# The last attention step's denominators, division and half sums moved from the attention block into the gates' block, with the expert weights loaded from ScalarE's queue

## The chip, the core and the metric

The kernel runs on one core of a Trainium2 chip. The metric is the device time in microseconds (us) of one execution, taken as the median over runs. The engines of the core are TensorE (PE in the profile), VectorE (DVE), ScalarE (ACT), GpSimd (POOL) and SyncE (SP); DMA transfers are issued by SyncE or ScalarE and run on 16 DMA engines that the queues share.

## What is computed

The input is (4, 64, 56, 56): four images of 64 channels and 3136 pixels. Three stages follow one another: a local attention by 7x7 windows with group norm, an attention over all pixels with gates, and a mixture of eight experts with the two best per token. Cut to the two stages at whose seam the change lies:

```python
# second stage, on t = tokens (4, 3136, 64), x = layernorm(t)
scores = a[:, :, None] + b[:, None, :] + einsum("bif,bjf->bij", x * wc, x)
attn = softmax(scores, axis=2) @ x
cat = concatenate([x, attn], -1)
z = tanh(cat @ z_w.T + z_b); r = sigmoid(cat @ r_w.T + r_b); f = sigmoid(cat @ f_w.T + f_b)
t = t + r * x + f * z
# third stage, on x = layernorm(t)
top_w, top_i = top_k(x @ Wg + bg, 2); top_w = softmax(top_w)
out = sum over e of w_dense[:, e] * (gelu(x @ W1[e] + b1[e]) @ W2[e] + b2[e])
t = t + out
```

## The kernel before

The program is a row of blocks. In a block each engine has an instruction stream of its own, the streams are ordered by semaphores, and at a block's end every engine waits for all others before the next block opens. There are four blocks: the preparation (line 113), the first stage (line 366), the attention (line 918) and `gates_and_experts` (line 1572).

**Tiling.** The images stand in pairs on the 128 partitions (64 channels each, `PAIRS` = 2), and the pixels are cut into `NCH` = 7 chunks of `CH` = 448 columns. The attention does 28 steps, one per image and chunk of queries (`B * NCH`). For each step TensorE computes scores for all keys, ScalarE takes their exponentials, and TensorE sums them against the values into `ps_a`. The values carry a column of ones, so row `C - 1` of each half of `ps_a` is a part of the softmax's denominator. Half of the keys is summed into partitions 0 to 63, the other half into 64 to 127.

**How a step is finished.** With n the number of the step:

1. ScalarE's `block_out(n)` (line 1194) copies `ps_a` to `stage`, a part of the tile `attn`.
2. SyncE's `denominators(n)` gathers the two denominator rows into `halves` as 16 x 28 (line 963), and moves the half of the sums that stands on the other partitions to `moved_half` (line 966).
3. VectorE's `invert(n)` adds the two and takes the reciprocal (lines 1350 and 1352).
4. SyncE stores it to DRAM as `rden_dram` (line 969), waits for it, and loads it back spread over 128 partitions (line 973).
5. GpSimd's `finish(n)` adds the two half sums (line 1010) and multiplies by the reciprocals (line 1014), and raises `divided`.

For steps 0 to 26 this runs beside the next steps. For step 27 nothing runs beside it, and the block ends after it.

**The gates' block.** SyncE first loads `ffn` (expert weights and constants, line 1575) and the second pair of `t1` into `tres` (line 1576). TensorE works on gates in steps of three (z, r, f), a step being one chunk of one pair: `gate_input` (line 1613) multiplies the normed input, `gate_sums` (line 1625) adds the attention's part, ScalarE's `tanh` (line 1805) reads the bank, and VectorE's `residual_of_gates` (lines 1903 to 1906) joins the three. An order written out by hand (`for i in range(FRONT)`) lays nine gate steps beside the second layer norm of the first pair: `turn` on TensorE from step 3 on, `turn_out` on ScalarE (a copy, line 1815, and a square, line 1818, which is written over the first pair's part of `attn`, where `stage` lies), `variance` and `normalize` on VectorE, `root` on GpSimd. ScalarE reads `ffn` first in its step 4 (line 1849). The last gate steps of the second pair, among them the one that reads the last chunk of the fourth image, are laid beside the experts much later. GpSimd starts its block by clearing `wt` (line 2103).

After that 28 units follow, one per image and chunk, in which TensorE computes the hidden layers (line 1748) and the outputs (line 1725) of the eight experts.

Of the kernel before, what the change touches and what calls it, by code (L numbers as in the profile page):

```python
# [14 lines left out]
ALU = mybir.AluOpType  # L15
# [4 lines left out]
B, C, H, W = 4, 64, 56, 56  # L20
# [685 lines left out]
def attention(nc, tok, tres, xa, xhat, xT, xs, vh, vl, wa, attn, early_added, last_in, t1_dram, in_t, rden_dram):  # L706
# [12 lines left out]
    with ExitStack() as ctx:  # L719
# [198 lines left out]
        with nc.Block() as block:  # L918
            @block.sync
            def _(sp):  # L920
# [56 lines left out]
                for i in range(B * NCH):  # L977
# [5 lines left out]
                    if i == (B - 1) * NCH:  # L983

                        sp.wait_ge(score_done, 2 * NCH * SL)
                        sp.dma_start(tres[:, 0, :], t1_dram[0]).then_inc(in_t[0], 16)
                for i in range(B * NCH - 2, B * NCH):
                    denominators(*divmod(i, NCH), i)
                sp.wait_ge(top_in, 32 * (B * NCH + B))
                sp.wait_ge(rden_in, 16 * B * NCH)  # L990

            @block.gpsimd
            def _(pool):
                pool.memset(mhalf[:, :], -0.5).then_inc(mhalf_set, 1)
                pool.memset(ones_row[:, :], 1.0).then_inc(ones_set, 1)
                pool.wait_ge(mhalf_set, 1)
                for t in range(PAIRS):
                    for g in range(NG):
                        w = group_rows(g)
                        rows = slice(2 * GROUP * g, min(2 * NT, 2 * GROUP * (g + 1)))  # L1000
                        pool.wait_ge(var_done, t * NG + g + 1)
                        pool.tensor_tensor(rstd[0:w, t, rows], var[0:w, t, rows], mhalf[0:w, rows],
                                           ALU.pow).then_inc(rstd_done, 1)

                def finish(m, k, n, par):

                    at = attn[sum_rows(m), 2 * (m // 2) + 1, columns_of(k)]
                    pool.wait_ge(divided, n + 2)
                    pool.wait_ge(half_in, (n + 1) * 16)
                    pool.tensor_tensor(at, stage[sum_rows(m), par, :], moved_half[sum_rows(m), par, :],  # L1010
                                       ALU.add).then_inc(halves_added, 1)
                    pool.wait_ge(rden_in, (n + 1) * 16)
                    pool.wait_ge(halves_added, n + 1)
                    pool.tensor_tensor(at, at, rden[sum_rows(m), :], ALU.mult).then_inc(divided, 1)

                pool.memset(mhalf[:, 0:1], -0.5).then_inc(divided, 1)
                pool.memset(mhalf[:, 1:2], -0.5).then_inc(divided, 1)
                for n in range(B * NCH):
                    finish(*divmod(n, NCH), n, n % 2)

            @block.tensor
# [243 lines left out]
            def _(v):  # L1265
# [119 lines left out]
                    if b < B - 1:  # L1385
                        query_rest(b + 1, q, i + NCH, ps_m[:, PROJECT_BANK, 0:CH])
                plain_steps(body)
                last = B * NCH - 1
                invert(last)


def gates_and_experts(nc, tok, ffn_c, wa, xhat, xT, attn, tres, in_t, t1_dram, out):

# [5 lines left out]
    with ExitStack() as ctx:  # L1401
        def sb(name, shape, dt=F32):
            return ctx.enter_context(nc.sbuf_tensor(name, shape, dt))
# [28 lines left out]
        part = sb("ge_part", [128, EP, CH])  # L1432
        total = sb("ge_total", [128, 2, CH])
        spread16 = sb("ge_spread16", [128, 2 * EP * 128], F16)
        ps = ctx.enter_context(nc.psum_tensor("ge_ps", [128, 8, BANK], F32))


# [88 lines left out]
        res_done = sem("ge_res_done")  # L1526
        sent = sem("ge_sent")

        W_TURNS = [((SECOND_AT + 5 + (g + 2) // 4, 2 * ((g + 2) % 4)), g) for g in range(NG)]

        def mat(name, i=0, n=128):
# [40 lines left out]
        with nc.Block() as block:  # L1572
            @block.sync
            def _(sp):
                sp.dma_start(ffn[:, :], ffn_c).then_inc(ffn_in, 16)
                sp.dma_start(tres[:, 1, :], t1_dram[1]).then_inc(in_t[1], 16)
                def stack(t, p):

                    sp.wait_ge(split, t * NG + (4 if p == 0 else NG))
                    at = cut(p)  # L1580
                    for i in range(2):
                        part_i = slice(64 * i, 64 * i + 64)
                        sp.dma_start(own16[t][0:64, i, at], hi[t][part_i, at]).then_inc(stacked[t][p], 16)
                        sp.dma_start(own16[t][64:128, i, at], lo[t][part_i, at]).then_inc(stacked[t][p], 16)

                for p in range(2):
                    stack(0, p)

                def body(b, k, u, before):
                    if (b, k) == (1, NCH - 2):  # L1590

                        for p in range(2):
                            stack(1, p)
                    sp.wait_ge(res_done, u + 1)
                    i = b % 2
                    sp.dma_start(bass.AP(tensor=out.tensor, offset=b * C * PIX + k * CH, ap=[[PIX, C], [1, CH]]),
                                 tres[64 * i:64 * i + 64, b // 2, columns_of(k)]).then_inc(sent, 16)
                units(sp, body)
                sp.wait_ge(sent, 16 * UNITS)

            @block.tensor
            def _(pe):
# [15 lines left out]
                def gate_sums(n):  # L1618

                    (t, k), j = divmod(n // 3, NCH), n % 3  # L1620
                    pe.wait_ge(input_done, n + 1)
                    for i in range(2):
                        part = slice(64 * i, 64 * i + 64)
                        other = slice(64 - 64 * i, 128 - 64 * i)
                        ins = pe.matmul(gate_bank(n)[part, 0:CH], wa[other, j * C:(j + 1) * C],  # L1625
                                        attn[other, 2 * t + 1, columns_of(k)], start=False, stop=True,
                                        tile_position=(64 - 64 * i, 64 * i))
                    ins.then_inc(gate_done, 1)
# [166 lines left out]
            def _(act):  # L1795
# [13 lines left out]
                def turn_out(t, g):  # L1809
# [5 lines left out]
                    act.copy(xT[0:w, t, here, :].rearrange("p n c -> p (n c)"), bank)  # L1815
                    if g == NG - 1:
                        act.wait_ge(var_done, t * NG + 1)
                    act.activation(squares(t, g).rearrange("p n c -> p (n c)"), bank,
                                   ACT.Square).then_inc(turned_out, 1)

# [12 lines left out]
                def weights_half(t, g):  # L1833
                    at, n = tokens_of(g)
                    act.wait_ge(w_turned, t * NG + g + 1)
                    act.copy(wt[0:16, t, at:at + n], side[0:16, 0:n]).then_inc(w_half, 1)

                act.wait_ge(dve, 1)
                for i in range(FRONT):
                    if i < PLAIN:  # L1840
# [48 lines left out]
            def _(v):  # L1889
# [94 lines left out]
                link(v.tensor_scalar(hb[:, :], tok[:, a:a + 2], 0.5, None, ALU.mult))  # L1984

                v.memset(lg[:, :, :], 0.0)
                for i in range(FRONT):
                    if i > BACK_D:
                        lower(i - BACK_D - 1)
# [15 lines left out]
                second_expert()  # L2005
                weights(0)
                v.wait_ge(wt_zero, 2)
                residual_of_gates(1, 0)
                weights_out(0, 0)

# [63 lines left out]
            def _(pool):  # L2074
# [27 lines left out]
                pool.memset(mhalf[:, :], -0.5).then_inc(wt_zero, 1)  # L2102
                pool.memset(wt[:, :, :].rearrange("p t n -> p (t n)").bitcast(F32), 0.0).then_inc(wt_zero, 1)
                pool.wait_ge(wt_zero, 2)
                for g in range(NG):
                    root(0, g)

# [72 lines left out]
def build(nc, x, conv_c, tok_c, ffn_c, out):  # L2180
# [4 lines left out]
    with ExitStack() as whole:  # L2185
        def sb(name, shape):
            return whole.enter_context(nc.sbuf_tensor(name, shape, F32))
# [22 lines left out]
        with nc.sbuf_tensor("attn", [128, B, PIX], F32) as attn:  # L2210
            with nc.sbuf_tensor("vh", [128, B, PIX], F16) as vh, nc.sbuf_tensor("vl", [128, B, PIX], F16) as vl:
# [1 line left out]
                xs = tres.rearrange("p t n -> p (t n)").bitcast(F16).rearrange("p (b n) -> p b n", b=B)  # L2213
                attention(nc, tok, tres, xhat, xhat, xT, xs, vh, vl, wa, attn, early_added, last_in, t1_dram,
                          in_t, rden_dram)
            gates_and_experts(nc, tok, ffn_c, wa, xhat, xT, attn, tres, in_t, t1_dram, out)


def conv_constants(w):
# [67 lines left out]
```

## Time and profile before

| | |
|---|---|
| median of 3 runs | 1950.81 us (1948.31 to 1952.43) |
| the profiled execution | 1950.62 us |
| its span | 1948.7 us |
| TensorE busy | 1691.5 us (87%) |
| VectorE busy | 1200.2 us (62%) |
| ScalarE busy | 1176.5 us (60%) |
| GpSimd busy | 696.9 us (36%) |

Times in the profile count from the start of the span. A row of a timeline gives the start, the duration (of all instructions merged in it), the engine, the line of the kernel, the operation with the tile written and those read, and how many; the bracket says how long the engine sat idle before and who ended that. SPq and ACTq are the DMA issues of SyncE and ScalarE. PEclk is TensorE's granted clock as a share of 2.4 GHz, so 0.50 is 1.2 GHz.

### The profile page before, as it was taken

How to read it: one execution, taken by the hardware profiler on the slowest of the kernel's cores; microseconds unless marked ns; L12 is line 12 of the kernel's file. 1: busy time of each engine (PE TensorE's matmuls, PEld its weight loads, DVE VectorE, ACT ScalarE, POOL GpSimd, SP SyncE). 2: the span in 40 equal slices, each digit the busy share in tenths (PEclk: the TensorE clock that was granted, in tenths of full speed). 3: DMA queues.
4: the chain of work that ended last, by engine and by line, in shares of the span. 5: the costliest groups of instructions: out<-in, count | busy, mean ns of one | idle time of the engine just before them, and what ended most of it. 6: DMA issues, size and time to landing. Idle time of an engine off the chain costs nothing. (4 is left out here: it accounts for less than half of the span.)

```text
span 1948.7 us, 33831 instructions
## 1 busy us (share of the span) xinstructions
PE 1691.5 (87%) x13143; PEld 622.7 (32%) x13143; DVE 1200.2 (62%) x1798; ACT 1176.5 (60%) x1605; POOL 696.9 (36%) x401
## 2 busy tenths in 40 slices
PE   4468778778765789999999999999897999999998
PEld 1011111111112434443433443344353334433333
DVE  3139999999985666666666666566265435453333
ACT  2799989989942445444444454444464556565664
POOL 0798978978856310000000000000130214332222
PEclk9799999999987689999999999999987999999999
DMA  2121211211221210000000000100121000010000
GB/s 98 82 101 48 84 37 48 84 44 41 84 95 70 87 34 16 16 15 15 16 16 13 14 15 16 46 15 16 22 79 32 8 5 8 8 41 8 8 10 9
DMA packets 27712, 73.27 MB, mean 38 GB/s; under 512 B 6968, under 2 KB 16184, under 8 KB 26160
## 3 DMA queue, kind: packets, MB, share of 16 engines
q1 hardware_dynamic: 27424, 70.31, 11.3%
q8 instruction: 100, 1.64, 0.4%
q10 hardware_dynamic: 144, 0.96, 0.1%
q14 instruction: 44, 0.36, 0.1%
HBM read 47.84 MB, written 13.62 MB: 32 GB/s over the span
## 5 line engine op out<-in xcount | busy, mean ns | idle before, releaser
L1362 DVE TENSOR_REDUCE at_mpart<-at_ps_m 128x1 f32<-128x384 f32 (+3 forms) x800 | 396.1, 556 | 167.8 <-PE at_ps_m L1072 167.3
L1215 ACT ACTIVATE at_prob<-at_ps_s 128x896 f32<-128x896 f32 x336 | 305.0, 917 | 317.3 <-PE at_ps_s L1090 309.4
L411 POOL TENSOR_TENSOR cm_diff<-front 128x1792 f32<-128x1792 f32 x98 | 320.5, 3274 | 68.9 <-POOLq L113 38.8
L477 DVE TENSOR_TENSOR cm_prod<-cm_ps_ev,win 128x1792 f32<-128x1792 f32 x168 | 333.0, 2018 | 5.3 <-ACT cm_ps_ev L531 1.3
L1881 ACT ACTIVATE ge_hid<-ge_ps,ffn 128x448 f32<-128x448 f32 x448 | 249.7, 634 | 122.1 <-PE ge_ps L1748 122.1
L1111 PE MATMUL at_ps_a<-at_prob,win 128*64 128x448 f32 x1344 | 292.0, 555 | 0.0
L1090 PE MATMUL at_ps_s<-vh,front 64*128 64x448 f16 x1344 | 253.6, 353 | 13.8 <-ACT at_prob L1215 7.8
L1090 PE MATMUL at_ps_s<-vl,front 64*128 64x448 f16 x1344 | 253.1, 352 | 0.0
L642 PE MATMUL cm_ps_acc<-cm_prod,cst 128*32 128x504 f32 x1456 | 197.4, 616 | 60.2 <-DVE cm_prod L477 26.9
L1010 POOL TENSOR_TENSOR attn<-attn 64x448 f32<-64x448 f32 x28 | 31.6, 1127 | 502.1 <-DMA attn<-attn 502.1
L1725 PE MATMUL ge_ps<-ge_hid,ffn 128*64 128x448 f32 x896 | 194.1, 554 | 0.5 <-DVE ge_part L2059 0.4
L517 ACT ACTIVATE cm_hid<-cm_ps_hid,cst 128x1792 f32<-128x1792 f32 x98 | 171.0, 1744 | 0.0
L1072 PE MATMUL at_ps_m<-front,vh 64*128 64x384 f16 (+3 forms) x800 | 161.6, 341 | 10.5 <-DVE at_mpart L1362 9.2
L1748 PE MATMUL ge_ps<-attn,w1h 128*128 128x448 f16 (+1 forms) x448 | 160.5, 358 | 0.0
L1748 PE MATMUL ge_ps<-attn,w1l 128*128 128x448 f16 (+1 forms) x448 | 159.1, 355 | 0.0
L510 ACT ACTIVATE cm_diff<-cm_diff 128x1792 f32<-128x1792 f32 x98 | 147.8, 1508 | 13.7 <-POOL cm_diff L411 13.7
L2052 DVE COPY ge_wide<-ge_ps 128x448 f32<-128x448 f32 x112 | 69.9, 624 | 134.5 <-PE ge_ps L1738 134.1
L596 PE MATMUL cm_ps_hid<-cm_diff,cst 32*32 32x448 f32 x2744 | 102.5, 554 | 55.6 <-ACT cm_hid L517 37.8
L418 POOL TENSOR_TENSOR cm_lg<-cm_lg,cm_topb 128x448 f32<-128x448 f32 x98 | 112.2, 1151 | 48.0 <-DVE cm_topb L465 48.0
L2059 DVE SCALAR_TENSOR_TENSOR ge_part<-ge_ps,ffn,ge_wide 128x448 f32<-128x448 f32 x112 | 76.4, 682 | 77.2 <-PE ge_ps L1725 75.6
L1111 PEld LDWEIGHTS at_ps_a<-at_prob,win 128*64 128x64 f32 x1344 | 82.2, 137 | 124.9 <-issue 95.3
L2116 POOL TENSOR_TENSOR ge_total<-ge_part 128x448 f32<-128x448 f32 x28 | 32.0, 1144 | 245.7 <-DVE ge_part L2059 245.7
(228 smaller groups left out, 1964.2 us busy)
## 6 DMA issues: line engine op xcount, KB each, us to landing
win<-x_dram SPq DMA_DIRECT2D x28, 868.0 KB
at_rden<-rden_dram SPq DMA_DIRECT2D x28, 224.0 KB, 3.3
x_dram<-win SPq DMA_DIRECT2D x4, 962.0 KB
conv_out<-cm_cout SPq DMA_DIRECT2D x28, 112.0 KB, 3.9
win<-x SPq DMA_DIRECT2D x2, 1568.0 KB, 13.3
t_dram<-front SPq DMA_DIRECT2D x2, 1568.0 KB, 7.3
attn<-attn SPq DMA_DIRECT2D x28, 112.0 KB, 2.3
front<-t_dram SPq DMA_DIRECT2D x2, 1568.0 KB, 9.2
```

The lines of the kernel that those rows point to most:

```text
L411: pool.tensor_tensor(diff[:, s % ND, 0:n, :].rearrange("p n (r c) -> p n r c", c=W), a.rearrange("p n (r c) -> p n r c", c=W), b, ALU.subt ...
L477: v.tensor_tensor(halves_of(s)[:, hs, :, 0:CH].rearrange("p s (r c) -> p s r c", c=W), ev.rearrange("p s (r c) -> p s r c", c=W), window_o ...
L517: act.activation(hid[0:n, s % 2, :, :], ps_hid[0:n, :, 0:CH], ACT.Relu, bias=vec("t2")[0:n]).then_inc(hrelu_done, 1)
L642: ins = pe.matmul(ps_acc[32 * r:32 * r + 32, hs, 0:CH + EXT], mat("tap_in", 32), halves_of(s)[:, hs, r, :], start=(k == 0), stop=(k == STE ...
L1072: pe.matmul(ps_m[0:w, j % RB, 0:n], queries, xs[rows, b, kb * KEYS:kb * KEYS + n], start=True, stop=True, tile_position=(64 * half, 0)).th ...
L1090: ins = pe.matmul(bank[:, a, :], xs[rows, m, at:at + TT], half[rows, m, columns_of(k)], start=(part + h == 0), stop=(part + h == 2), tile_ ...
L1111: ins = pe.matmul(ps_a[64 * a:64 * a + 64, at], xT[:, m // 2, key, 64 * i:64 * i + 64], moving, start=(s == 0), stop=(s == SL - 1), tile_p ...
L1215: act.activation(prob_of(s)[0:w, 0:a, :], ps_s[0:w, (s + 1 - par) % 2, 0:a, 0:CH], ACT.Exp).then_inc(exp_done, 1)
L1362: v.tensor_reduce(mpart[0:w, a, part:part + 1], ps_m[0:w, j % RB, 0:rough_columns(e)], AX.X, ALU.max).then_inc(rough_max, 1)
L1725: ins = pe.matmul(out_bank(b, k, ep)[64 * a:64 * a + 64, 0:CH], mat("w2", n, C), hid[:, j % NHB, :], start=(h == 0), stop=(h == 1), tile_p ...
L1748: ins = pe.matmul(hidden_bank(j)[:, 0:CH], w[:, n * 128:(n + 1) * 128], own16[b // 2][:, b % 2, columns_of(k)], start=(h == 0), stop=(h == 1))
L1881: act.activation(hid[:, j % NHB, :], hidden_bank(j)[:, 0:CH], ACT.Gelu, bias=mat("b1", n, 1)).then_inc(gelu_done, 1)
```

## The change

The finishing of step 27 after ScalarE's copy is taken out of the attention block and put into the gates' block. SyncE starts that block with the gathers and the moved half, waits for VectorE's reciprocal, stores it, waits, loads it spread, and then issues the second pair's `t1` load. VectorE does the sum and the reciprocal after its two small setup instructions and ahead of its loop. GpSimd adds the halves and multiplies after clearing `wt` and ahead of its first root. The tile `wide`, used otherwise in the experts' units, holds the spread reciprocals; `halves` and `den` get small tiles of their own. Three waits for `divided` are added: on TensorE ahead of the gate sum that reads the last chunk, on ScalarE ahead of the first square over `stage`, on VectorE ahead of the first residual of the second pair. The `ffn` load is issued by ScalarE as its first instruction of the block.

```diff
-                for i in range(B * NCH - 2, B * NCH):
-                    denominators(*divmod(i, NCH), i)
+                denominators(B - 1, NCH - 2, B * NCH - 2)
                 sp.wait_ge(top_in, 32 * (B * NCH + B))
-                sp.wait_ge(rden_in, 16 * B * NCH)
+                sp.wait_ge(rden_in, 16 * (B * NCH - 1))
...
-                for n in range(B * NCH):
+                for n in range(B * NCH - 1):
                     finish(*divmod(n, NCH), n, n % 2)
...
                 plain_steps(body)
-                last = B * NCH - 1
-                invert(last)
...
+        DP, DN = 16, CH // 16
+        halves = sb("ge_halves", [DP, 2, DN])
+        den = sb("ge_den", [DP, DN])
+        rden = wide
...
             def _(sp):
-                sp.dma_start(ffn[:, :], ffn_c).then_inc(ffn_in, 16)
+                for a in range(2):
+                    sp.dma_start(halves[:, a, :], stage[64 * a + C - 1:64 * a + C, :]
+                                 .rearrange("p (a n) -> p a n", n=DN)).then_inc(gathered, 16)
+                sp.dma_start(moved_half[kept_rows, :], stage[moved_rows, :]).then_inc(half_in, 16)
+                sp.wait_ge(inverted, 1)
+                sp.dma_start(rden_dram.rearrange("o (a n) -> (o a) n", n=DN), den[:, :]).then_inc(rden_sent, 16)
+                sp.wait_ge(rden_sent, 16)
+                sp.dma_start(rden[:, :], rden_dram.broadcast_to([128, CH])).then_inc(rden_in, 16)
                 sp.dma_start(tres[:, 1, :], t1_dram[1]).then_inc(in_t[1], 16)
...
                     pe.wait_ge(input_done, n + 1)
+                    if (t, k, j) == (PAIRS - 1, NCH - 1, 0):
+                        pe.wait_ge(divided, 1)
...
+                    if (t, g) == (0, 0):
+                        act.wait_ge(divided, 1)
                     act.activation(squares(t, g).rearrange("p n c -> p (n c)"), bank,
                                    ACT.Square).then_inc(turned_out, 1)
...
+                act.dma_start(ffn[:, :], ffn_c).then_inc(ffn_in, 16)
                 act.wait_ge(dve, 1)
...
                 v.memset(lg[:, :, :], 0.0)
+                v.wait_ge(gathered, 32)
+                link(v.tensor_tensor(den[:, :], halves[:, 0, :], halves[:, 1, :], ALU.add))
+                v.reciprocal(den[:, :], den[:, :]).then_inc(inverted, 1)
...
                 v.wait_ge(wt_zero, 2)
+                v.wait_ge(divided, 1)
                 residual_of_gates(1, 0)
...
                 pool.wait_ge(wt_zero, 2)
+                at = attn[kept_rows, B - 1, columns_of(NCH - 1)]
+                pool.wait_ge(half_in, 16)
+                pool.tensor_tensor(at, stage[kept_rows, :], moved_half[kept_rows, :], ALU.add).then_inc(halves_added, 1)
+                pool.wait_ge(rden_in, 16)
+                pool.wait_ge(halves_added, 1)
+                pool.tensor_tensor(at, at, rden[kept_rows, :], ALU.mult).then_inc(divided, 1)
                 for g in range(NG):
                     root(0, g)
```

## Rows read from the trace of the kernel before

**Rows 1.** The page: busy times, and the granted clock in 40 slices.

```profile
PE 1691.5 (87%) x13143; PEld 622.7 (32%) x13143; DVE 1200.2 (62%) x1798; ACT 1176.5 (60%) x1605; POOL 696.9 (36%) x401
PEclk9799999999987689999999999999987999999999
```

**Rows 2.** The chain that ended last, at the seam: start, us, what.

```profile
1414.82 0.04 issue
1414.86 2.50 PE ge_ps L1613 x6
```

**Rows 3.** Timeline of all engines from 1404 to 1415: the seam.

```profile
1404.76 0.56 PE L1111 MATMUL at_ps_a<-at_prob_last,win 128*64 128x224 f32 x4
...
1405.37 0.53 ACT L1194 COPY attn<-at_ps_a 128x448 f32<-128x448 f32 x1 [1.05 <-PE at_ps_a L1111]
1405.93 1.16 SPq L963 DMA_DIRECT2D at_halves<-attn  x2
...
1408.20 0.18 DVE L1350 TENSOR_TENSOR at_den<-at_halves 16x28 f32<-16x28 f32 x1 [19.06 <-DMA at_halves<-attn]
...
1409.56 1.12 POOL L1010 TENSOR_TENSOR attn<-attn 64x448 f32<-64x448 f32 x1 [14.37 <-DMA attn<-attn]
1410.09 0.34 SPq L973 DMA_DIRECT2D at_rden<-rden_dram  x1
1413.39 1.12 POOL L1014 TENSOR_TENSOR attn<-attn,at_rden 64x448 f32<-64x448 f32 x1 [2.71 <-DMA at_rden<-rden_dram]
1414.83 0.34 SPq L1575 DMA_DIRECT2D ffn<-ffn_c  x1
```

**Rows 4.** Timelines of single engines in the gates' block.

```profile
1415.16 2.72 POOL L2103 MEMSET wt<- 128x3136 f32 x1
...
1418.54 0.64 ACT L1805 ACTIVATE ge_hid<-ge_ps,tok 128x448 f32<-128x448 f32 x1 [12.64 <-PE ge_ps L1625]
...
1421.69 0.63 DVE L1903 SCALAR_TENSOR_TENSOR ge_hid<-ge_hid,win 128x448 f32<-128x448 f32 x1 [6.11 <-ACT ge_hid L1805]
...
1429.71 1.35 PE L1613 MATMUL ge_ps<-win,tok 64*64 64x448 f32 x6
...
1430.30 0.60 ACT L1818 ACTIVATE attn<-ge_ps 128x512 f32<-128x512 f32 x1
1431.77 0.63 ACT L1805 ACTIVATE ge_hid<-ge_ps,tok 128x448 f32<-128x448 f32 x1 [0.86 <-PE ge_ps L1625]
...
1434.01 0.63 DVE L1903 SCALAR_TENSOR_TENSOR ge_hid<-ge_hid,win 128x448 f32<-128x448 f32 x1 [1.25 <-ACT ge_hid L1805]
...
1435.32 1.90 ACT L1849 CAST w1h<-ffn 128x2048 f16<-128x2048 f32 x1
...
1478.71 0.62 DVE L1903 SCALAR_TENSOR_TENSOR ge_part<-ge_part,win 128x448 f32<-128x448 f32 x1
```

**Rows 5.** Windows: us, busy of PE, PEld, DVE, ACT, POOL, clock, DMA share, GB/s.

```profile
1406.00:1414.80 8.80, 0.00 (x0) 0.00 (x0) 0.49 (x2) 0.00 (x0) 2.24 (x2) 0.73 0.20 40
1414.80:1420.00 5.20, 5.14 (x24) 2.24 (x28) 0.56 (x2) 0.66 (x2) 2.79 (x2) 0.50 0.78 275
1420.00:1422.00 2.00, 2.00 (x22) 0.88 (x16) 0.31 (x1) 1.25 (x2) 0.00 (x0) 0.94 1.04 446
...
1488.00:1492.00 4.00, 3.41 (x11) 1.32 (x13) 1.07 (x2) 1.62 (x3) 0.00 (x0) 0.57 0.01 4
```

**Rows 6.** TensorE's timeline inside attention: two idle stretches.

```profile
880.73 0.40 PE L1090 MATMUL at_ps_s<-vh,front 64*128 64x448 f16 x2 [1.12 <-DMA vl<-at_mrow]
...
1059.02 0.36 PE L1090 MATMUL at_ps_s<-vh,front 64*128 64x448 f16 x2 [1.11 <-DMA vl<-at_mrow]
```

**Rows 7.** The window after the first of these, columns as in rows 5.

```profile
880.90:884.30 3.40, 3.40 (x16) 1.22 (x14) 1.29 (x3) 0.92 (x1) 0.00 (x0) 0.50 0.00 0
```

**Rows 8.** DMA issues: tiles, queue, count, KB each, us from issue to landing.

```profile
ffn<-ffn_c SPq DMA_DIRECT2D x1, 2082.0 KB, 8.3
...
cst<-conv_c ACTq DMA_DIRECT2D x1, 936.0 KB, 7.5
```

More of the change, by code:

```diff
@@ L1387, in _, with gates_and_experts @@
                 plain_steps(body)
-                last = B * NCH - 1
-                invert(last)
-def gates_and_experts(nc, tok, ffn_c, wa, xhat, xT, attn, tres, in_t, t1_dram, out):
+def gates_and_experts(nc, tok, ffn_c, wa, xhat, xT, attn, tres, in_t, t1_dram, rden_dram, out):
     with ExitStack() as ctx:
@@ L1434, in gates_and_experts @@
         spread16 = sb("ge_spread16", [128, 2 * EP * 128], F16)
+        DP, DN = 16, CH // 16
+        halves = sb("ge_halves", [DP, 2, DN])
+        den = sb("ge_den", [DP, DN])
+        rden = wide
+        last = (B * NCH - 1) % 2
+        stage = attn[:, 0, 0:2 * CH].rearrange("p (a n) -> p a n", a=2)[:, last, :]
+        moved_half = attn[:, 0, 2 * CH:4 * CH].rearrange("p (a n) -> p a n", a=2)[:, last, :]
+        kept_rows, moved_rows = (slice(64, 128), slice(0, 64)) if (B - 1) % 2 == 0 else (slice(0, 64), slice(64, 128))
         ps = ctx.enter_context(nc.psum_tensor("ge_ps", [128, 8, BANK], F32))
@@ L1527, in gates_and_experts @@
         sent = sem("ge_sent")
+        gathered = sem("ge_gathered")
+        half_in = sem("ge_half_in")
+        inverted = sem("ge_inverted")
+        rden_sent = sem("ge_rden_sent")
+        rden_in = sem("ge_rden_in")
+        halves_added = sem("ge_halves_added")
+        divided = sem("ge_divided")
         W_TURNS = [((SECOND_AT + 5 + (g + 2) // 4, 2 * ((g + 2) % 4)), g) for g in range(NG)]
@@ L2215, in build @@
                           in_t, rden_dram)
-            gates_and_experts(nc, tok, ffn_c, wa, xhat, xT, attn, tres, in_t, t1_dram, out)
+            gates_and_experts(nc, tok, ffn_c, wa, xhat, xT, attn, tres, in_t, t1_dram, rden_dram, out)
 def conv_constants(w):
```

## The prediction

> **What bounds the kernel now.** The page comes first: TensorE is busy for 87% of the span and its granted clock is near full, except in some slices [rows 1]. A shortened vector or DMA instruction is therefore worth nothing in most places; what can be worth something is a stretch in which TensorE has nothing to do. The change touches one place, the seam between the attention block and the gates' block, so I read the timeline of every engine there, then the chain of waits, then the clock in small windows.
>
> The seam is a plain serial chain [rows 3]. TensorE's last attention matmuls end at 1404.76 + 0.56 = 1405.32. ScalarE copies the sums to `stage` until 1405.90. SyncE issues the gathers at 1405.93, VectorE adds the halves at 1408.20, GpSimd adds the moved half at 1409.56, the spread reciprocals are requested at 1410.09, and GpSimd multiplies from 1413.39 to 1414.51. Only then does the barrier open: SyncE's first issue of the next block stands at 1414.83, 0.32 us after GpSimd's end, and TensorE's first gate matmul at 1414.86 [rows 2, 3]. The chain that ends last has that matmul in it [rows 2], so the gates' first instruction sets the end of the kernel. TensorE stands still for 1414.86 - 1405.32 = 9.54 us.
>
> The idle stretch has a second price. The granted clock is 0.73 on average while TensorE waits, which is full speed and then half; it is 0.50 (1.2 GHz) from 1414.8 to 1420 and returns to 2.4 GHz soon after 1420 [rows 5]. The gates start at half speed.
>
> **What the change takes away.** The attention block now ends with ScalarE's copy at 1405.90; SyncE's remaining waits are for transfers of the step before, long landed. With the same 0.32 us for the barrier, the new block opens at 1406.22 instead of 1414.83: 8.6 us less. Bounds: the barrier was measured with four engines waiting long and one arriving last. Now TensorE arrives 0.6 us before the copy's end and ScalarE last. No row shows what these two need to go on at once; the nearest one is GpSimd, which arrived last and began its memset of `wt` at 1415.16, 0.65 us after its end, behind a VectorE instruction and a small memset [rows 3, 4]. I take 0.32 and keep 3 us for instructions that have to be fetched, the size of the wait for a small transfer in the same chain (1410.09 to 1413.39) [rows 3]. That leaves 5.6 us as the low end of this term.
>
> **What the clock gives back.** If TensorE is idle only for some 0.9 us (1405.32 to 1406.25), the clock may never fall. At half speed the first gate matmul stood at 1414.86, the first tanh at 1418.54 and the first VectorE step at 1421.69, 6.83 us after the start. Four steps later the same order at full clock is 1429.71, 1431.77 and 1434.01: 4.30 us [rows 4]. The difference is 2.5 us. From the first VectorE step on nothing is changed, so I carry the gain through to the end. Bounds: the whole 2.5 if the clock stays up; if it falls, less. Two idle stretches of TensorE inside attention show that both happen: after 1.11 us of idleness at 1059.02 the following matmuls keep their 0.36 us, after 1.12 us at 880.73 the clock is at 0.50 for 3.4 us [rows 6, 7]. Such a fall costs half of its 3.4 us, 1.7 us, and leaves 0.8 of the 2.5. I take the full 2.5, since the new gap is shorter than both.
>
> **What it adds, and what hides it.** The same chain now runs inside the new block. Added to the time of the block's start, 1406.22 for 1405.93, everything moves 0.3 us: VectorE's add at 1408.5, reciprocal done by about 1409.0, GpSimd's product done at 1414.8.
>
> VectorE waits for the gathers ahead of its whole block. Its first real work is the first residual, which needs three tanhs: 1406.25 + 4.30 = 1410.55. The cover is 1.5 us. Nothing is queued behind that wait but the residuals, and behind these ScalarE's tanhs of the third step on. Cost 0.
>
> GpSimd clears `wt` first, 2.72 us [rows 4], until about 1409.3, when the moved half is just arriving (its add stood 3.6 us after the first issue, at 1409.56 for 1405.93). Then it waits up to 1414.8. Behind it stand the square roots; the first needs squares that ScalarE writes only after its fourth step. Cost 0.
>
> ScalarE waits for `divided` before its first square, which overwrites `stage`. That square stood at 1430.30, after the change 11.1 us earlier, at 1419.2 [rows 4]: cover 1419.2 - 1414.8 = 4.4 us. TensorE's and VectorE's own waits for `divided` come later still; VectorE's residual of the second pair was at 1478.71 [rows 4]. Cost 0.
>
> The `ffn` load moves from SyncE to ScalarE's queue. ScalarE's issue is short work ahead of a tanh that is over 2 us off. The load landed 8.3 us after its issue [rows 8], which makes about 1415, and its first reader stood at 1435.32, now 1424.2 [rows 4]: cover 9 us. The `t1` load of SyncE now stands behind the wait for the reciprocals' store, about 4 us into the block; its reader is the one at 1478.71, now 1467.6. Both cost 0.
>
> **The one contested term** is that the `ffn` load of 2082 KB and the four small transfers now run at once, while the chain of before had the DMA engines to itself. No row shows a small transfer beside a large one of another queue; the one transfer from ScalarE's queue, `cst`, had 7.5 us to land [rows 8]. From below the delay is 0: the gathers are issued no later than the load [rows 8]. From above every small transfer waits for the whole load, to 1406.25 + 8.3 = 1414.6. Then the first residual is 1414.6 + 0.6 = 1415.2 in place of 1410.55, a loss of 4.6 us. I take 0: the gathers are 1.8 KB each, issued in the same moment as the load, and 1.5 us of their delay and 4.4 us of the rest are free. This is the least certain of my choices.
>
> The Trainium skill, DMA: Bandwidth & Descriptors, section Queues, rings and completion order, speaks against this change: each DMA engine alternates between the queues that have work, a packet at a time, and a completion signal lands only after all earlier writes of that engine, across its queues. By that rule the gathers' signals could stand behind load packets, and the sum would move from 11.1 toward the 6.5 us of the bound above; no row here shows two queues in use at once, so the trace neither bears it out nor refutes it.
>
> **The sum.** 8.6 + 2.5 + 0 = 11.1 us. The profiled execution took 1950.62 (span 1948.7 and 1.92 around it), 0.19 below the median of the runs, so 1939.5 against it and 1950.81 - 11.1 = 1939.7 against the median. I forecast 1939.7.
>
> **The rivals.**
> 1. *The clock falls once in or after the seam.* For it: the 880.73 row. Against: the gap is shorter than there. Gain 11.1 - 1.7 = 9.4, time 1941.4. The later part of the gates has more such stretches (0.57 at 1488 to 1492 [rows 5]); where each fall lands moves with the start of the block, by one more or one fewer of 3.4 us, which is 1.7 us to either side: 1938.0 to 1941.4 for the main case, and 1943.1 here.
> 2. *The small transfers queue behind the load.* VectorE's gather wait takes the barrier's place. Gain 6.5, time 1944.3; halfway, 1942.
> 3. *The barrier costs more once TensorE and ScalarE arrive late.* Up to 3 us, and then the idle stretch is 4 us and part of the clock's gain goes too: gain 5.6 to 8.1, time 1942.7 to 1945.2.
> 4. *It doesn't do what it says:* some engine reaches the barrier only at about 1414, and the time is the same, 1950.8. SyncE's waits at the block's end would have to do it; its last one is now for a transfer of the step before, so I see no way but a mistake in reading.
> 5. *Slower.* One mechanism: the gathers' delay holds VectorE. It is free for 1.5 us, then costs one for one; it decides when it exceeds 1.5 + 11.1 = 12.6 us for even, and 16.5 us for 0.2% slower (1955), twice what the whole load needed to land.
>
> **How the numbers follow.** Main case 46%, rival 1 20%, rival 2 18%, rival 3 9%, rival 4 5%, rival 5 2%. Something within 0.2% (3.9 us) is about what a measurement of this kernel can't tell from no change; the three runs of before lie 4.1 us apart. Only rivals 4 and 5 miss it, and a little of the worst of 2 and 3 added up: faster 0.92, same 0.06, slower 0.02. The range takes in the main case with its clock shift (1938.0 and less by another stretch, 1937), rival 1 and rival 2 whole: 1937 to 1944.5.
>
> **What the new profile should show.** TensorE's idle stretch at the seam about 1 us instead of 9.55, with the granted clock at 1.00 through it. First gate matmul within 0.5 us of the end of ScalarE's copy. First residual 4.3 us after that matmul. VectorE's reciprocal before the third tanh ends, and no idle time of VectorE, ScalarE or TensorE put down to a DMA. GpSimd's product at 1415 to 1419, before ScalarE's first square. The forecast is wrong if VectorE's first residual waits for the gathers, if ScalarE's first square waits for GpSimd, or if the first gate matmul comes more than 1 us after the copy.

## The result and the profile after

The changed kernel took 1946.72 us (median of 20 runs, 1942.26 to 1948.90), the kernel before 1951.88 us (20 runs, 1946.77 to 1953.54). The ratio is 0.9975, 95% interval 0.9968 to 0.9982: 4.9 us less, between 3.5 and 6.2. The forecast was 11.1 us less and a time of 1939.7 with a range up to 1944.5. The direction was right; the gain is under half of the forecast, and the time is 2.2 us above the range's end. Of these 2.2 us, 1.1 are no part of the change: the kernel before has its median at 1951.88 here and had it at 1950.81 in the three runs that the forecast started from. Without them the time would still be outside.

The seam itself, all engines from 1402 to 1423, in the order of time:

```profile
1402.86 0.53 ACT L1193 COPY attn<-at_ps_a 128x448 f32<-128x448 f32 x1 [1.05 <-PE at_ps_a L1110]
1403.66 0.35 ACTq L1862 DMA_DIRECT2D ffn<-ffn_c  x1
1403.66 1.17 SPq L1589 DMA_DIRECT2D ge_halves<-attn  x2
1403.69 1.34 PE L1633 MATMUL ge_ps<-win,tok 64*64 64x448 f32 x6 [0.89 <-PEq L918]
...
1405.80 0.63 ACT L1827 ACTIVATE ge_hid<-ge_ps,tok 128x448 f32<-128x448 f32 x1 [2.41 <-PE ge_ps L1647]
...
1412.29 0.18 DVE L2013 TENSOR_TENSOR ge_den<-ge_halves 16x28 f32<-16x28 f32 x1 [7.88 <-DMA ge_halves<-attn]
...
1412.75 0.55 DVE L1928 SCALAR_TENSOR_TENSOR ge_hid<-ge_hid,win 128x448 f32<-128x448 f32 x1
...
1416.05 0.64 ACT L1827 ACTIVATE ge_hid<-ge_ps,tok 128x448 f32<-128x448 f32 x1 [5.57 <-DVE front L1931]
...
1416.74 0.59 PE L1633 MATMUL ge_ps<-win,tok 64*64 64x448 f32 x2 [4.34 <-ACT ge_hid L1827]
```

Set it beside [rows 3] and [rows 4]. TensorE's idle stretch of 9.55 us is 0.89 us, and the gates start 0.30 us after ScalarE's copy ends (1403.69 and 1403.39). The first tanh follows 2.11 us later, the time of full clock. So far it is as forecast. Then VectorE waits 7.88 us for the gathers, ScalarE 5.57 us for VectorE, TensorE 4.34 us for ScalarE. The first residual starts at 1412.75, 9.06 us after the first gate matmul, not 4.3. A wait of VectorE for the gathers was the first of the signs by which the prediction said it would be known to be wrong.

The DMA issues of 1403 to 1427 say what the gathers waited with (columns: tiles, queue, count, KB each, us from issue to landing):

```profile
ffn<-ffn_c ACTq DMA_DIRECT2D x1, 2082.0 KB, 8.8
...
ge_wide<-rden_dram SPq DMA_DIRECT2D x1, 224.0 KB, 4.7
attn<-attn SPq DMA_DIRECT2D x1, 112.0 KB, 7.7
ge_halves<-attn SPq DMA_DIRECT2D x2, 1.8 KB, 7.5
rden_dram<-ge_den SPq DMA_DIRECT2D x1, 1.8 KB, 1.3
```

In the kernel before the same gathers (1.8 KB) reached VectorE 2.3 us after their issue, 1405.93 to 1408.20 [rows 3]. Here two transfers of very different size, issued in the same moment from two queues, end together: 1403.66 + 8.8 = 1412.46 for the load, 1412.27 for the second of the two gathers. The packets of the queues (q10 is ScalarE's, q1 SyncE's; packets, MB, share of the 16 DMA engines' time) show the hold. The first line is for the window 1407 to 1408: no packet of SyncE's queue had moved by its end, 4.3 us after the first gather's issue. The next two are for 1409 to 1410:

```profile
q10 hardware_dynamic: 28, 0.47, 109.2%
...
q10 hardware_dynamic: 27, 0.45, 106.7%
q1 hardware_dynamic: 26, 0.00, 1.8%
```

So the wait has two parts. In the kernel before, the first packets of the gathers moved 1.2 us after the issue and the sum started 1.1 us after them (1405.93, 1407.1, 1408.20). Here the two parts are 4.5 and 4.1 us (1403.66, 1408.2, 1412.29), and in the second part the queues moved about one packet each in turn, 26 and 27 from 1409 to 1410.

And the late residual had a consequence of its own, to be read in windows (columns as in [rows 5]):

```profile
1403.00:1404.00 1.00, 0.30 (x2) 0.22 (x4) 0.17 (x1) 0.39 (x1) 0.07 (x2) 1.00 0.00 0
1412.50:1416.70 4.20, 0.00 (x0) 0.00 (x0) 4.13 (x7) 0.65 (x2) 2.07 (x1) 1.00 0.29 64
...
1418.20:1421.00 2.80, 2.80 (x13) 0.39 (x5) 2.73 (x5) 1.27 (x2) 1.46 (x1) 0.50 0.93 390
```

The clock stays at 1.00 through the seam, as forecast. It falls to 0.50 after TensorE's new idle stretch of 4.34 us, at about 1417.6, and is back at 1.00 at about 1421.05, 3.4 us later.

**A measure that leaves most of the noise out.** ScalarE's last copy ends at a different time in each profile (1405.90 before, 1403.39 after), though nothing ahead of it changed. So I count two stretches from that end: to the start of the fifth residual (VectorE's first instruction of it, at 1434.01 in [rows 4]), and to the end of the span. Before they are 28.1 and 542.8 us, after 23.0 and 538.3. The gain of 4.5 us inside the profiles agrees with the 4.9 us of the runs, and it is all there by the fifth residual (5.1).

### The profile page after: what moved, and what is told of

Its sections match the earlier page's. It is cut to its first block and busy times, and to the rows that moved or that the text cites. A ratio compares the mean times of both kernels' runs of the same rounds, so it can differ in the third digit from the quotient of the medians.

```text
span 1941.7 us, 33831 instructions
## 1 busy us (share of the span) xinstructions
PE 1695.3 (87%) x13143; PEld 622.5 (32%) x13143; DVE 1198.4 (62%) x1798; ACT 1176.5 (61%) x1605; POOL 702.6 (36%) x401
## 5 line engine op out<-in xcount | busy, mean ns | idle before, releaser
L596 PE MATMUL cm_ps_hid<-cm_diff,cst 32*32 32x448 f32 x2744 | 107.0, 577 | 53.5 <-ACT cm_hid L517 35.8
```

## The experiments

Ten kernels were run, each beside the kernel before. The runs give the ratio; first, fifth and rest come from one profile each. "First" and "fifth" are the starts of these residuals, counted from the end of ScalarE's last copy; "rest" is the stretch to the end of the span.

| kernel | first | fifth | rest | ratio to before, 95% interval |
|---|---|---|---|---|
| before | 15.8 | 28.1 | 542.8 | |
| changed | 9.4 | 23.0 | 538.3 | 0.9975, 0.9968 to 0.9982 |
| e1_load_after | 4.6 | 16.9 | 532.1 | 0.9942, 0.9929 to 0.9956 |
| e2_load_first | 10.1 | 24.3 | 539.6 | 0.9976, 0.9966 to 0.9985 |
| e3_load_pieces | 6.7 | 18.9 | 534.5 | 0.9955, 0.9941 to 0.9968 |
| e4_queue_alone | 15.8 | 28.1 | 542.9 | 0.9993, 0.9984 to 1.0002 |
| e5_late_product | 4.6 | 16.9 | 532.0 | 0.9947, 0.9934 to 0.9960 |
| e6_load_kept_late_product | 9.4 | 23.0 | 538.3 | 0.9978, 0.9969 to 0.9986 |
| e7_warm | 13.1 | 25.4 | 541.4 | 0.9987, 0.9978 to 0.9996 |
| e8_scalar_later | 4.6 | 17.5 | 532.1 | 0.9949, 0.9935 to 0.9962 |
| e9_sum_later | 4.6 | 16.9 | 532.4 | 0.9945, 0.9931 to 0.9960 |
| e10_busy_wait | 9.2 | 21.3 | 536.4 | 0.9968, 0.9955 to 0.9980 |

My theory after the result: the `ffn` load, now issued beside the gathers, holds them up, and VectorE's wait passes it on. The rival: something else at the block's start is slow (gathers from a tile just written, GpSimd beside VectorE).

**1. The load behind the spread load.**

```diff
                 sp.dma_start(rden[:, :], rden_dram.broadcast_to([128, CH])).then_inc(rden_in, 16)
+                sp.dma_start(ffn[:, :], ffn_c).then_inc(ffn_in, 16)
                 sp.dma_start(tres[:, 1, :], t1_dram[1]).then_inc(in_t[1], 16)
...
-                act.dma_start(ffn[:, :], ffn_c).then_inc(ffn_in, 16)
```

> The changed kernel with one thing moved: the ffn load is issued by SyncE after the spread load of the reciprocals instead of by ScalarE at the block's start. Theory (the load holds up the gathers): VectorE's sum comes 2.3 to 2.8 us after SyncE's first issue instead of 8.6, the first residual 4.3 us after the first gate matmul instead of 9.1, TensorE has no idle stretch of 4.3 us and its clock does not fall in the first 15 us of the block. Gain over the kernel before 8.5 to 11 us (0.9944 to 0.9956). Rival (the gathers are slow at a block's start for a reason of their own, such as reading a tile just written, whatever else is loaded): the sum still comes 7 to 8.6 us after the issue and the gain stays at 4 to 6 us (0.997 to 0.998).

1940.90 us against 1950.97, ratio 0.9942. Three lines of its timeline (VectorE, VectorE, GpSimd), whose first issue of the block stood at 1407.25:

```profile
1409.55 0.18 DVE L2013 TENSOR_TENSOR ge_den<-ge_halves 16x28 f32<-16x28 f32 x1 [1.55 <-DMA ge_halves<-attn]
...
1411.58 0.87 DVE L1928 SCALAR_TENSOR_TENSOR ge_hid<-ge_hid,win 128x448 f32<-128x448 f32 x1 [1.50 <-ACT ge_hid L1828]
...
1415.92 1.13 POOL L2139 TENSOR_TENSOR attn<-attn,ge_wide 64x448 f32<-64x448 f32 x1 [3.96 <-DMA ge_wide<-rden_dram]
```

The gathers need 2.3 us again, and the first residual waits for ScalarE, not for a DMA. TensorE's clock stays at 1.00 for the first 40 us of the block. The rest is 10.7 us shorter than before, against the forecast's 11.1, which took the contested term at 0. The medians lie 10.1 us apart and the ratio gives 11.3, a little above the 8.5 to 11 that I expected. The rival falls: the same transfers from the same tile are fast once the load is out of their way.

**2. The load ahead of the gathers on one queue.** In the changed kernel, `ffn` is issued by SyncE as its first instruction of the block.

> The changed kernel with the ffn load on SyncE's queue ahead of the gathers, so that one queue holds both in this order. Theory (it makes no difference which queue the load is on, the small transfers end only when it has ended): VectorE's sum 8 to 9.5 us after the block's first issue, as in the changed kernel (8.6), gain over before 4 to 5.5 us (0.9972 to 0.998). Rival (two queues take turns at each DMA engine, so that ScalarE's queue spared the gathers part of the wait): the sum comes clearly later than with two queues, 10 us or more after the first issue, and the gain falls to 3 us or less (0.9985 and up).

Ratio 0.9976, the same as the changed kernel. VectorE's sum started at 1410.25, 9.4 us after the first issue at 1400.87 (changed kernel 8.6):

```profile
1410.25 0.18 DVE L2013 TENSOR_TENSOR ge_den<-ge_halves 16x28 f32<-16x28 f32 x1 [8.63 <-DMA ge_halves<-attn]
```

Of the 0.8 us more, 0.4 are the load's own issue, which stands ahead of the first gather's (1401.27), so a queue of its own for the load spared the gathers some 0.4 us of a wait that is 6 us too long. The expectation that it makes little difference holds. The first residual is 0.7 us later than in the changed kernel and the fifth 1.4 us (24.3); the clock fell here too.

**3. The load in nine pieces.**

```diff
-                act.dma_start(ffn[:, :], ffn_c).then_inc(ffn_in, 16)
+                for c in range(0, FFN_N, 512):
+                    at = slice(c, min(FFN_N, c + 512))
+                    act.dma_start(ffn[:, at], ffn_c[:, at]).then_inc(ffn_in, 16)
```

> The changed kernel with the ffn load cut into nine loads of at most 512 columns (2 KB a row instead of 16.7 KB), all issued by ScalarE at the block's start. Theory of turns (a DMA engine alternates between queues with whole rows as the unit): with rows an eighth as long the gathers wait little, VectorE's sum comes 3 to 4.5 us after the issue, and most of the lost time comes back (gain 8 to 10 us). Theory of totals (the small transfers end when all that was issued before or with them has ended): only the first piece or two are ahead of the gathers, which gives about the same 3 to 4.5 us; the two differ for the spread load, which is issued when all pieces are: by turns it lands within 4 us, by totals only once the whole load has landed, 8 to 9 us after the block's start. Rival (the wait is not the load's doing): nothing changes, sum at 8 us or later. ScalarE spends 9 x 0.35 = 3.2 us on issues, which may put its first tanh 1 us later.

Ratio 0.9955, which is 8.8 us and inside the 8 to 10 that I expected. VectorE's sum came 3.65 us after SyncE's first issue (1409.15 for 1405.50). What tells the two theories apart is the store of the reciprocals, 1.8 KB, issued when most pieces were out. These are DMA issues of 1404 to 1428:

```profile
ffn<-ffn_c ACTq DMA_DIRECT2D x8, 256.0 KB, 4.7
...
ge_wide<-rden_dram SPq DMA_DIRECT2D x1, 224.0 KB, 5.0
attn<-attn SPq DMA_DIRECT2D x1, 112.0 KB, 4.0
ffn<-ffn_c ACTq DMA_DIRECT2D x1, 34.0 KB, 5.3
ge_halves<-attn SPq DMA_DIRECT2D x2, 1.8 KB, 3.0
rden_dram<-ge_den SPq DMA_DIRECT2D x1, 1.8 KB, 5.0
```

The store was issued at 1409.70 and took 5.0 us, where it takes 1.3 with no load open. It ended with the pieces issued before it, not after an early turn of its own, as the theory of totals has it. Its packets show how: 28 of SyncE's queue moved only from 1413 to 1414, beside 226 of ScalarE's, so most of the 5.0 us had gone by before its packets moved at all. The spread load was not even issued until 1414.72, 9.2 us into the block, so that load, on which I had meant to tell the two theories apart, could not do it. ScalarE's nine issues took 4.54 us, not the 3.2 that I worked out, and its first tanh waited for them. This is why the first residual is 2.1 us later than in the first experiment.

**4. The other queue by itself.** The kernel before, with the `ffn` load issued by ScalarE.

> The kernel before with only the ffn load moved to ScalarE's queue; the last step's chain stays in the attention block. Theory: nothing waits for ffn within 15 us of its issue and no small transfer runs beside it, so the time is that of before within 0.1% (0.999 to 1.001). Rival (the second queue by itself costs or gains): a difference of more than 0.1%.

Ratio 0.9993 with 1 inside its interval, and the rest is 542.9 for 542.8. Changing the queue alone is worth nothing.

**5 and 6. GpSimd's product out of VectorE's way.** In both, the product and its wait for `rden_in` stand behind GpSimd's seven roots, and ScalarE's first square waits for `halves_added` and `inverted` in place of `divided`. Experiment 5 has the load behind the spread load, experiment 6 has it as in the changed kernel.

```diff
-                pool.wait_ge(rden_in, 16)
-                pool.wait_ge(halves_added, 1)
-                pool.tensor_tensor(at, at, rden[kept_rows, :], ALU.mult).then_inc(divided, 1)
                 for g in range(NG):
                     root(0, g)
+                pool.wait_ge(rden_in, 16)
+                pool.wait_ge(halves_added, 1)
+                pool.tensor_tensor(at, at, rden[kept_rows, :], ALU.mult).then_inc(divided, 1)
```

> The kernel with the ffn load behind the spread load (the first experiment), and GpSimd's product moved behind its seven roots; ScalarE's first square then waits for the half sum and the reciprocal instead of for the product. Theory (a VectorE instruction that runs beside GpSimd's tensor operation stands until that one is over): without the product beside the residuals no VectorE instruction of the first four residuals takes over 0.7 us except beside the half sum, the fourth step's tanh waits 0.95 us less, and the stretch from ScalarE's copy of the last sums to the end shortens by 0.5 to 1.4 us against the first experiment (532.1 us there); the ratio to before is 0.9935 to 0.9945, which the rounds alone cannot tell from the first experiment. Rival (the long VectorE instruction has another cause, such as the ffn load's writes): it stays, at the same place in time, and nothing is gained.

> The changed kernel with its ffn load as it is, and only the product moved behind the roots. Theory (the load's hold on the gathers is the main loss): the first residual still starts 9 us after the first gate matmul, the second long VectorE subtraction of 1.44 us is gone, the stretch from ScalarE's copy to the end is 0.5 to 1.5 us shorter than the changed kernel's 538.3, gain over before 5 to 6.5 us. Rival (GpSimd beside VectorE is the main loss): the gain goes to 8 us or more.

The long VectorE instruction beside the product went away in both, as its theory said. Nothing was gained: fifth residual 16.9 and 16.9, 23.0 and 23.0; rest 532.0 for 532.1, and 538.3 for 538.3. In the first experiment the fourth residual started at 12.9 and in experiment 5 at 12.4, but the fifth waits for a tanh that stands behind `turn` and `turn_out`, and there the half microsecond is absorbed. In experiment 6 already the fourth starts when it does in the changed kernel, 18.4: there it waits for a tanh, and the tanh for TensorE at half clock. My expectation of 0.5 to 1.5 us was wrong.

**7. TensorE kept busy through the old seam.** The kernel before with matmuls added that nobody reads:

```diff
                         sums(B - 1, B * NCH - 1, s, a)
+                pe.wait_ge(rough_max, B * MAXIMA)
+                pe.wait_ge(top_half, B * NCH)
+                for j in range(44):
+                    pe.matmul(ps_m[:, 0, 0:CH], xs[0:64, B - 1, 0:TT], vh[0:64, B - 1, columns_of(0)],
+                              start=True, stop=True, tile_position=(0, 0))
```

> The kernel before with 44 matmuls added that nobody reads (fp16, 448 columns, into a free PSUM bank), issued by TensorE behind its last attention sums, so that it is busy for about 8 us of its idle stretch. Theory (the idle stretch costs the clock of the first 5 us of the gates): the granted clock stays at 1.00 through the seam, the first residual starts 4.3 us after the first gate matmul instead of 6.8, and the time falls by 2.5 us (0.9982 to 0.9992). Rival (the slow start is not the clock's: cold weights or waits): still 6.8, and no change. Some 1 us of the gain can go if the added matmuls end before the barrier and TensorE is idle again.

1947.44 us against 1950.27, ratio 0.9987: 2.5 us less, between 0.8 and 4.3, with work added. Windows of this kernel, to be set beside the first two of [rows 5]:

```profile
1406.00:1414.80 8.80, 7.85 (x43) 3.82 (x43) 0.61 (x3) 0.00 (x0) 2.25 (x2) 1.00 0.16 40
1414.80:1420.00 5.20, 5.20 (x48) 2.40 (x51) 1.47 (x4) 2.54 (x4) 2.79 (x2) 1.00 0.86 304
```

The first residual starts 4.29 us after the first gate matmul (1418.97 for 1414.68). The clock's term of the forecast was right in mechanism and size, up to the fifth residual, which is 2.7 us earlier (0.16 of these from an earlier first matmul). In this one profile only 1.4 us reached the end; the low-clock stretches between 1455 and 1490 do not lie where they lie in the profile before, and that they took the rest is my reading, not shown.

**8. The load from ScalarE, but later.** In the changed kernel, the load is issued behind ScalarE's three tanhs of the first step.

> The changed kernel with the ffn load still on ScalarE's queue, but issued behind ScalarE's three tanhs of the first step, some 4 us into the block. Theory (when the load is issued counts, not the queue): the gathers land in about 2.3 us, the first residual comes 4.3 us after the first gate matmul, and the gain is that of the first experiment, 9.5 to 11 us; the spread load, issued about the same time as the ffn load, lands later than there, GpSimd's product comes up to 6 us later, and ScalarE's first square may wait up to 1.5 us for it. Rival (ScalarE's queue is the trouble): the gain stays near the 5 us of the changed kernel.

Ratio 0.9949, rest 532.1. It is the moment of the issue that counts, not the queue. The load now holds up the spread load (9.2 us to land), and ScalarE's first square waits for the product, a little longer than the 1.5 us that I allowed:

```profile
1422.62 0.60 ACT L1842 ACTIVATE attn<-ge_ps 128x512 f32<-128x512 f32 x1 [1.92 <-POOL attn L2140]
```

That wait of 1.9 us makes the fifth residual 0.6 us late (17.5), and by the sixth it is gone (21.9, and 21.8 in the first experiment).

**9. The load as it is, VectorE's sum behind its second residual.**

```diff
-                v.wait_ge(gathered, 32)
-                link(v.tensor_tensor(den[:, :], halves[:, 0, :], halves[:, 1, :], ALU.add))
-                v.reciprocal(den[:, :], den[:, :]).then_inc(inverted, 1)
...
                     if i < NCH:
                         residual_of_gates(0, i)
+                    if i == 1:
+                        v.wait_ge(gathered, 32)
+                        link(v.tensor_tensor(den[:, :], halves[:, 0, :], halves[:, 1, :], ALU.add))
+                        v.reciprocal(den[:, :], den[:, :]).then_inc(inverted, 1)
```

It has the late product of experiment 6 too.

> The changed kernel with its ffn load at the block's start on ScalarE's queue, so that the gathers are held as long as there; only VectorE's wait, sum and reciprocal stand behind its second residual, and GpSimd's product behind the roots. Theory (the loss is VectorE's wait ahead of its residuals and nothing else of the late transfers): the gathers still land 8.6 us after their issue, yet the first residual starts 4.3 us after the first gate matmul, TensorE has no idle stretch of 4 us, the stretch from ScalarE's copy to the end is 532 to 533.5 us (changed kernel 538.3), gain over before 9.5 to 11 us. Rival (the late half sum or the late reciprocals cost as well, by ScalarE's first square): the square waits 1 us or more and the stretch stays at 534 or above.

1939.65 us against 1948.77, ratio 0.9945, rest 532.4. The gathers are still held (7.5 us to land, as in the changed kernel; GpSimd's half sum, which waits for the moved half, starts 9.1 us after SyncE's first issue at 1407.46), and it costs nothing:

```profile
1411.79 0.63 DVE L1929 SCALAR_TENSOR_TENSOR ge_hid<-ge_hid,win 128x448 f32<-128x448 f32 x1 [3.58 <-ACT ge_hid L1827]
...
1416.56 1.29 POOL L2138 TENSOR_TENSOR attn<-attn 64x448 f32<-64x448 f32 x1 [6.04 <-DMA attn<-attn]
```

So the whole loss goes through one instruction: VectorE's wait for `gathered` ahead of its residuals. That the late product alone gains nothing, experiment 6 has shown.

**10. TensorE kept busy while the residual is late.** In the changed kernel, at the place of the 4.34 us:

```diff
                         for n in range(3 * i, 3 * i + 3):
+                            if n == 10:
+                                for _ in range(5):
+                                    pe.matmul(ps[:, 5, 0:CH], mat("centre"), xhat[:, 0, columns_of(0)], start=True,
+                                              stop=True)
                             gate_input(n)
```

> The changed kernel with five matmuls added that nobody reads (float32, 448 columns, into a free PSUM bank), at the place where TensorE is idle for 4.3 us because the residuals are late. VectorE's late start stays. Theory (the clock falls because of that idle stretch and costs about half of the 3.4 us it is low, less what the slack of the first steps takes up): the clock stays at 1.00 through the first 30 us of the block, the fifth residual starts 0.5 to 1.3 us earlier than 22.97 us after ScalarE's copy, and the stretch to the end is 537 to 538. Rival (the fall is hidden, and VectorE's long subtraction beside GpSimd makes up the rest of the loss): fifth residual at 22.9 as before. By the rounds alone this cannot be told from the changed kernel.

The first residual is as late as before (9.2), the clock does not fall before the sparse stretch 46 us into the block, and the fifth residual starts at 21.3 in place of 23.0. Two lines of TensorE's timeline:

```profile
1415.01 4.03 PE L1706 MATMUL ge_ps<-win,tok 128*128 128x448 f32 x10
1419.31 0.59 PE L1633 MATMUL ge_ps<-win,tok 64*64 64x448 f32 x2 [0.27 <-ACT ge_hid L1831]
```

The fall of the clock was worth 1.7 us, more than the 0.5 to 1.3 that I expected. The rest is 536.4 for 538.3, below the 537 to 538 that I expected. This rests on the profiles: the changed kernel and experiment 6, both with the fall, have the fifth residual at 23.0, this one has it at 21.3. The ratios, 0.9968 and 0.9975, have intervals that overlap.

## Why the prediction was wrong

**The seam (8.6 us): right.** First gate matmul 0.30 us after the copy's end, before 8.96: 8.66 us. TensorE and ScalarE arriving late at the barrier cost nothing; rival 3 did not happen.

**The clock (2.5 us): right in itself.** Experiment 7 shows 4.29 us in place of 6.83 from the first gate matmul to the first residual. Rival 1 as I placed it, a fall at the seam, was in none of the profiles with the short gap.

**The contested term (0 taken, 4.6 the bound): this is the step that failed.** The gathers waited for the load. The first residual came 4.76 us late (9.36 for 4.60 in the first experiment), so the upper bound was the value, and to 0.2 us. What misled me was the reason beside the choice: small size and the same moment of issue. A size of 1.8 KB did not spare the gathers, and the 1.5 us of cover is little against a load of 8.8 us.

The prediction also said that no row shows two queues in use at once and that the trace neither bears the rule of turns out nor refutes it. That was true of the rows it had picked, not of the trace of the kernel before: in its first microseconds ScalarE's queue loads `cst` while SyncE's loads the input, both issued from 0.74 on. From 4 to 6 us SyncE's queue moved 62 packets and ScalarE's 55. The 936 KB of `cst` took the 7.5 us of [rows 8], where `ffn`, over twice as large, took 8.3 us. The price of sharing could be seen there, for large transfers at least.

The rule that spoke of two queues, DMA: Bandwidth & Descriptors of the Trainium skill, section Queues, rings and completion order, pointed the right way. Its turns packet by packet agree with the 26 and 27 packets from 1409 to 1410, and with the 62 and 55 above. They do not say why the gathers' first packets came 3.3 us later after their issue than in the kernel before. Its other sentence, a completion that lands only after all earlier writes of the engine, is not told apart by any run: the store of experiment 3 did complete after the pieces, but its packets had themselves moved late.

**The rivals were priced as exclusive.** Rival 2 alone gave a gain of 6.5 us. A late residual makes TensorE wait, the wait makes the clock fall, and the fall has the price that I had given to rival 1, 1.7 us. Experiment 10 measured 1.7 us. Together: of the 6.1 us by which the fifth residual is late against the first experiment, 1.7 are the clock's and 4.4 the late start's (21.3 - 16.9). With the prediction's own terms 11.1 - 4.6 - 1.7 = 4.8 us, and 4.9 were measured. That the two meet to 0.1 us is luck: with the terms as measured it is 10.7 - 4.4 - 1.7 = 4.6 us, against 4.5 in the profile. The time fell outside the range because its upper end was rival 2 without its consequence, and by 1.1 us more because of the kernel before's own median.

**What cost nothing, as forecast:** the late half sum and product (experiment 9 has both and its fifth residual at 16.9; for what the half sum may cost by running beside VectorE see below), the `t1` load behind the reciprocals, the `ffn` load's own landing. GpSimd's product ran from 1418.94 to 1420.40, ahead of the first square at 1422.66.

**What would have been better.** Four kernels keep the move and have the whole gain, 0.9942 to 0.9949: the load behind the spread load, the same with the late product, the load behind ScalarE's first tanhs, and VectorE's sum behind its second residual. Their intervals do not part them; the first is the smallest edit. Its 10.1 us between the medians (10.7 in the profile) is what the move is worth, and issuing the load at the block's start took half of it away.

## What to carry to other kernels

Here a transfer of a few KB that something waited for was late whenever a load of 2 MB was issued beside or ahead of it, and the other issuing engine's queue did not separate them: order the issues by who waits first. In the kernels that kept the gathers fast they had landed before the load was issued. A load issued directly behind them was not run; the spread load, with the load issued 0.4 us behind it in experiment 1, took 4.4 us to land in place of 3.2. If the load must be early, move the wait instead: put the waiting instruction behind work that is ready. And when a rival is a new wait, price what that wait sets off, here the clock of the engine that idles, inside the same rival.

## What the runs showed that was not expected

**A VectorE addition that ran into GpSimd's tensor operation ended only after it.** In the changed kernel, VectorE and GpSimd:

```profile
1412.74 2.07 POOL L2136 TENSOR_TENSOR attn<-attn 64x448 f32<-64x448 f32 x1 [6.03 <-DMA attn<-attn]
...
1413.86 1.44 DVE L1930 TENSOR_TENSOR ge_hid<-ge_hid 128x448 f32<-128x448 f32 x1
...
1418.94 1.46 POOL L2139 TENSOR_TENSOR attn<-attn,ge_wide 64x448 f32<-64x448 f32 x1 [4.13 <-DMA ge_wide<-rden_dram]
1419.45 1.44 DVE L1930 TENSOR_TENSOR ge_hid<-ge_hid 128x448 f32<-128x448 f32 x1
```

The addition normally takes 0.62 us. Here it ends 0.49 us after GpSimd in both cases (1415.30 for 1414.81, 1420.89 for 1420.40), and GpSimd's 1.12 us became 2.07 and 1.46. It goes both ways: the two VectorE instructions ahead of the first addition, at 1412.75 and 1413.22, also ran beside GpSimd's and kept their length (0.55 and 0.60), and it was GpSimd's that grew. The Trainium skill, SBUF — State Buffer, section Who interferes with whom, has such a lock on a shared port; the trace agrees. Taking the product away from the residuals gained nothing at the end in experiments 5 and 6. The long addition beside the half sum stayed in the changed kernel and in experiments 6 and 10, so the 4.4 us of the late start contain what it cost, 0.8 us at most; no run separates it.

**The first steps of a block absorb lateness up to a point.** VectorE 0.5 us late (first experiment), VectorE 1.2 us late at the third residual (experiment 9, 11.0 for 9.8), ScalarE 1.9 us late (experiment 8): each was gone by the fifth or sixth residual. A start 4.8 us late was not; 4.4 us of it stayed.

**Still open.** The gathers' packets started 4.5 us after the issue while the load's packets ran, in place of 1.2 us, and what holds this start was not found. Experiment 2 shows that it is no matter of one queue or two; experiment 3 shows such a late start again, for the store.
